# One fp4 quantizer for two token tiles, five split query blocks and shift halves on VectorE in an attention and FFN kernel

## The chip, the cores and the metric

One core of one Trainium2 chip. The metric is the device time of one launch in microseconds (us); lower is better. Engines are called PE (TensorE), DVE (VectorE), ACT (ScalarE), POOL (GpSimd) and SP (SyncE, whose queue issues the DMAs).

## What is computed

x has 8 batches of 1024 tokens of 128 numbers. A layer of latent attention with 8 heads is added to x, then a gated FFN whose inputs are quantized to fp4 in blocks of 16:

```python
x = x + _L0_attn_ref(_layernorm(x), ...)
x = x + _L0_ffn_ref(_layernorm(x), ...)

def _L0_attn_ref(h_t, ...):
    c_q, c_kv = h_t @ W_DQ + b_DQ, h_t @ W_DKV + b_DKV
    ...                                # q, k: 128 + 32 numbers a head; v: 128 a head, from c_kv
    attn = jax.nn.softmax(jnp.einsum('bhsd,bhtd->bhst', q, k) * scale, axis=-1)
    return jnp.einsum('bhst,bhtd->bhsd', attn, v_c) ... @ W_O + b_O

def fp4_quant_dequant(x):              # xb: blocks of 16 along the last dimension
    scale = jnp.maximum(jnp.max(jnp.abs(xb), -1, keepdims=True) / 6.0, 1e-12)
    xn = xb / scale
    return _GRID[jnp.searchsorted(_MID, jnp.abs(xn))] * jnp.sign(xn) * scale

def _L0_ffn_ref(x, w_gate, w_up, w_down):        # 128 -> 352 -> 128
    h = jax.nn.silu(fp4_linear(x, w_gate)) * fp4_linear(x, w_up)
    return fp4_linear(h, w_down)                 # fp4_linear quantizes both of its operands
```

## The kernel before

A batch b is 8 tiles of 128 tokens, and a head h of it takes 16 score products (u = 0 to 15, two halves of 512 queries for each of 8 key tiles). So 64 heads run one after the other (n = 8 b + h), each in eight steps d of two scores. Every engine has its own instruction list in program order, written out by hand in a function `batch`; engines meet only through semaphores.

Attention. In step d PE makes `score` for u = 2d and 2d + 1, and two `probe` products for a head that lies 24 products ahead; ACT makes exp of each score tile into `prob` (a ring of NRING = 6 tiles) and `above` of the first probe; DVE's `reduce_probe(d)` (`probe_max`) reduces both probes to the row maximum. When the eight maxima of the next head are there, PE turns them (`turn_max`, d = 5), ACT writes the negated high part (`shift_high`), DVE the low part (`shift_low`), SP copies both into two rows of the next head's query operand (`load_shift`).

The values are made in two ways. For the first NSPLIT = 6 blocks of 128 queries POOL subtracts the bf16 top of prob (`prob_lo`) and PE multiplies both parts in `split_values`, two 65-column products a block and key tile, 96 a head. The last two blocks go through `whole_values` in f32, four key tiles at a time (GROUP), 256 columns wide, then `move_context` (DVE), `turn_values` (PE) and `normalize_whole` (DVE). F_TILES says behind which step the tiles of `split_values` go; the last two tiles and half of the f32 ones lie in the next head's d = 0 and d = 1. An exp waits until both kinds of products have read the tile six places back.

FFN. It runs one batch behind the attention, one token tile a head, in stages that lie a head apart. With i = n - 8: tile i gets context, output product, residual and layernorm (`turn_context` to `normalize_x2`) and x is quantized to `xq` (stage 1); tile i - 1 goes through `turn_xq`, `gate_product`, `up_product`, tanh, `gate`, `up` and the first half of the gated row's quantizer (stage 2); tile i - 2 through the second half, `turn_hq`, `down_out`, `add_out`, store (stage 3). A `Quantizer` is nine DVE instructions (largest, scales, invert, divide, exponents, steps, add, subtract, store), each of which waits for the one before. `xquant` works on 128 columns, `hquant` on 352, in two chains whose parts lie between the eight reduces. After batch 7 a tail does the last 8 tiles without attention beside them.

## Time and profile before

| | |
|---|---|
| time, median of 3 runs | 1508.89 us (1508.43 to 1511.58) |
| the profiled execution | 1508.97 us |
| its span, first to last instruction | 1507.2 us |
| TensorE's mean granted clock | 0.944 of 2.4 GHz |
| instructions | 34396 |
| start, before the first batch | about 80 us |
| tail, after the last head | from about 1431 us |

Busy time is per engine and does not add up over them. PE's busy time counts the fill of a product as well, so starts of neighbouring products tell its rate better. Tables by stretch have: from and to, length, busy us and instructions of PE, PEld (weight loads), DVE, ACT and POOL (or of the one asked for), then the granted clock (1.00 is 2.4 GHz, 0.50 is 1.2), the DMA share and GB/s. A releaser behind a wait is the instruction that ended it.

### The profile page before, as it was taken

The numbers are of one execution on the slowest core, as the hardware profiler recorded it, in microseconds if no ns is written. First come the engines' busy times: TensorE is split into PE (matmuls) and PEld (weight loads), VectorE is DVE, ScalarE is ACT, GpSimd is POOL, SyncE is SP. The second block draws the span as 40 slices with busy tenths as digits, with TensorE's granted clock in tenths as the row PEclk, the third lists the DMA queues.
The fourth block names the chain that finished last, engine by engine and source line by source line (L and its number), as shares of the span: only waits on it lengthen the run. The fifth ranks groups of instructions, "written<-read, shape, count | busy, mean of one in ns | idle before, by whom it ended". The sixth has DMA issues, their size and how long they took to land.

```text
span 1507.2 us, 34396 instructions
## 1 busy us (share of the span) xinstructions
PE 1296.3 (86%) x11297; PEld 910.4 (60%) x11297; DVE 1202.5 (80%) x3475; ACT 1032.2 (68%) x2147; POOL 1038.9 (69%) x1695
## 2 busy tenths in 40 slices
PE   6588998889889888989888988989889898888875
PEld 4355565666566665656666665666656665666543
DVE  3265666889888888888888887988898888888787
ACT  3267777877678776877677766877768777777521
POOL 3067777767777777777778677777777677788810
PEclk7679999999999999999999999999999999999966
DMA  2210011101100111101111011101110011100000
GB/s 72 66 39 23 14 49 37 29 16 57 46 27 27 28 50 32 32 23 57 41 28 30 20 47 42 34 23 48 41 31 23 5 57 46 34 9 9 11 16 13
DMA packets 58665, 50.23 MB, mean 33 GB/s; under 512 B 15621, under 2 KB 43078, under 8 KB 58488
## 3 DMA queue, kind: packets, MB, share of 16 engines
q1 hardware_dynamic: 58488, 48.03, 11.3%
q8 instruction: 91, 1.49, 0.4%
q14 instruction: 86, 0.70, 0.2%
HBM read 10.04 MB, written 4.19 MB: 9 GB/s over the span
## 4 chain that ended last, share of the span: by engine, by line
DVE 45%; PE 33%; issue 11%; ACT 7%; POOL 2%; SPq 1%; DVEq 0%; DMA 0%; ACTq 0%; POOLq 0%
DVE pair_max L864 12%; PE values_ps L1324 6%; PE scores_ps L1296 6%; PE rowmax_ps L1280 4%; ACT above L622 4%; PE values_ps L1310 2%; PE values_ps L1312 2%; DVE quant_x L320 2%; DVE quant_x L326 2%; DVE hidden L936 2%; DVE xq L345 2%; DVE gated L930 2%; DVE quant_h L341 2%; DVE context L881 2%; DVE quant_h L308 2%
## 5 line engine op out<-in xcount | busy, mean ns | idle before, releaser
L564 POOL TENSOR_TENSOR prob_lo<-prob 128x256 f16<-128x256 f32 x1024 | 627.9, 633 | 379.7 <-ACT above L622 371.9
L672 ACT ACTIVATE prob<-scores_ps 128x512 f32<-128x512 f32 x1024 | 607.9, 601 | 168.2 <-PE scores_ps L1296 167.6
L864 DVE CUSTOM_DVE_ANT_0 pair_max<-rowmax_ps,above 128x512 f32<-128x512 f32 x512 | 351.9, 687 | 157.5 <-ACT above L622 139.2
L1296 PE MATMUL scores_ps<-cq,kk 100*128 100x512 f32 x1024 | 414.2, 471 | 30.6 <-ACT prob L672 27.2
L566 POOL TENSOR_TENSOR prob_lo<-prob 128x256 f16<-128x256 f32 x512 | 341.6, 667 | 4.5 <-ACT prob L672 4.5
L622 ACT ACTIVATE above<-rowmax_ps 128x512 f32<-128x512 f32 x512 | 304.6, 595 | 39.3 <-PE rowmax_ps L1280 38.9
L1280 PE MATMUL rowmax_ps<-kk,cq 98*128 98x512 f32 x512 | 219.2, 428 | 31.4 <-DVE row_max L864 31.1
L1310 PE MATMUL values_ps<-cval,prob 128*128 128x65 f16 x3072 | 235.5, 195 | 6.2 <-POOL prob_lo L566 4.9
L1310 PEld LDWEIGHTS values_ps<-cval,prob 128*128 128x128 bf16 x3072 | 212.9, 101 | 36.0 <-issue 18.5
L1312 PE MATMUL values_ps<-cval,prob_lo 128*128 128x65 f16 x3072 | 234.1, 195 | 0.0
L1296 PEld LDWEIGHTS scores_ps<-cq,kk 100*128 100x128 f32 x1024 | 176.8, 195 | 90.7 <-ACT prob L672 65.3
L1280 PE MATMUL rowmax_ps<-kk_diff,cq 98*128 98x512 f32 x512 | 210.9, 412 | 8.5 <-DMA kk_diff<-stage_hi 8.2
L1312 PEld LDWEIGHTS values_ps<-cval,prob_lo 128*128 128x128 f16 x3072 | 203.7, 99 | 6.1 <-issue 4.6
L1324 PE MATMUL values_ps<-prob,c_full 128*64 128x256 f32 x1024 | 144.3, 404 | 35.4 <-DVE context L898 35.4
L1280 PEld LDWEIGHTS rowmax_ps<-kk,cq 98*128 98x128 f32 x512 | 100.7, 197 | 91.5 <-DVE row_max L864 71.4
L1324 PEld LDWEIGHTS values_ps<-prob,c_full 128*64 128x64 f32 x1024 | 64.3, 141 | 108.1 <-DVE context L898 58.2
L1280 PEld LDWEIGHTS rowmax_ps<-kk_diff,cq 98*128 98x128 f32 x512 | 100.4, 196 | 27.2 <-issue 9.0
L547 POOL TENSOR_TENSOR rstd<-var_eps,minus_half 128x1 f32<-128x1 f32 x64 | 35.0, 546 | 44.8 <-DVE var_eps L919 44.8
L871 DVE SCALAR_TENSOR_TENSOR shift_lo<-miscA,shift_hi 8x128 fp32r<-8x128 f32 x64 | 17.8, 278 | 53.3 <-ACT shift_hi L636 53.2
L636 ACT ACTIVATE shift_hi<-miscA 8x128 fp32r<-8x128 f32 x64 | 17.0, 266 | 56.5 <-PE miscA L1285 55.9
L341 DVE TENSOR_TENSOR quant_h<-quant_h 128x352 f32<-128x352 f32 (+2 forms) x71 | 54.1, 762 | 0.1
L640 ACT COPY context_t<-miscB 128x256 f32<-128x256 f32 x56 | 20.9, 372 | 45.8 <-PE miscB L1336 45.8
(215 smaller groups left out, 2019.4 us busy)
## 6 DMA issues: line engine op xcount, KB each, us to landing
kk<-stage_hi SPq DMA_DIRECT2D x128, 66.0 KB
kk<-stage_hi SPq DMA_DIRECT2D x128, 64.0 KB
kk<-stage_lo SPq DMA_DIRECT2D x128, 64.0 KB
kk_diff<-stage_hi SPq DMA_DIRECT2D x64, 66.0 KB
x_in<-in_L_attn_h_t_dram SPq DMA_DIRECT2D x8, 512.0 KB, 4.5
x_res<-in_L_attn_h_t_dram SPq DMA_DIRECT2D x64, 64.0 KB, 1.9
out_dram<-y SPq DMA_DIRECT2D x64, 64.0 KB
cq<-cq SPq DMA_DIRECT2D x8, 392.0 KB
```

The source lines that it names most:

```text
L341: self.chain.mark(nc.vector.tensor_tensor(self.a, self.a, self.b, ALU.subtract))
L547: pool.tensor_tensor(rstd2[:, :], var_eps2[:, :], minus_half[:, 0:1], ALU.pow).then_inc(rstd2_ready, 1)
L564: pool.tensor_tensor(prob_lo[:, r, part], prob[:, r, part], prob_hi[:, r, part], ALU.subtract)
L566: pool.tensor_tensor(prob_lo[:, r, HALF:HALF + SPLIT], prob[:, NRING + r, 0:SPLIT], prob_hi[:, NRING + r, 0:SPLIT], ALU.subtract).then_inc ...
L622: nc.scalar.activation(above[:, j % 2, :], rowmax_ps[0][:, :], ACT.Relu).then_inc(above_ready, 1)
L672: nc.scalar.activation(prob[:, u % 2 * NRING + tile % NRING, :], scores_ps[u % 2][:, :], ACT.Exp).then_inc(prob_ready, 1)
L864: nc.vector.tensor_tensor_reduce(out=pair_max[:, :], in0=rowmax_ps[1][:, :], in1=above[:, j % 2, :], scale=1.0, scalar=LOWEST, op0=ALU.add ...
L1280: mm(rowmax_ps[second][:, :], cq[par][0][0:QK, j * P:(j + 1) * P], kk[h][0:QK, cols(1)] if second else kk_diff[h][:, :], start=True, stop= ...
L1296: mm(to[:, :], kk[h][:, t * P:(t + 1) * P], cq[par][h % 2][:, cols(half)], start=True, stop=True)\
L1310: mm(to, prob_hi[:, slot, at * P:(at + 1) * P], cval[par][:, t, 0:CW], start=(t == 0 and s == 0), stop=False, skip_group_check=True)
L1312: last = mm(to, prob_lo[:, r, s * P:(s + 1) * P], cval[par][:, t, 0:CW], start=False, stop=(t == NT - 1), skip_group_check=True)
L1324: mm(values_ps[1][k * FW:(k + 1) * FW, 0:HALF - SPLIT], c_full[par][:, t, :], prob[:, r, SPLIT:], start=(t < 2), stop=(t >= NT - 2)).then_ ...
```

## The change

NSPLIT becomes 5: `split_values` makes 80 products a head, `prob_lo`'s third part has 128 columns for 256, `whole_values` has 384 columns for 256 and goes in pairs of tiles, `turn_values` makes three products for two. The two quantizers become one over a buffer `wide` of 480 columns, x of tile i beside the gated row of tile i - 1; its store moves behind `reduce_probe(0)` of the next head. `turn_xq` moves from d = 0 to d = 1, and ACT's copy of it from u = 1 to u = 3. DVE splits the maxima before the turn instead of after it; ACT makes one copy of 16 rows; both shift DMAs wait for it alone. For h = 0 `turn_context` moves to d = 2. In the tail each pass makes `gate` and `up` of tile i - 1 first, then one chain for x of tile i and the gated row of tile i - 1, with one pass less.

```diff
-    GROUP = 4
-    NSPLIT = 6
+    NSPLIT = 5
     SPLIT = NSPLIT * P - HALF
-    F_TILES = {2: (0, 1), 4: (1, 3), 6: (3, 5), 7: (5, 6)}
+    F_TILES = {4: (0, 3), 7: (3, 6)}
+    P_TILES = {5: (0, 2), 6: (2, 4)}
+    P_TILES_NEXT = {1: (4, 6), 2: (6, 8)}
+    WIDE = D + I
...
+        wide = sb("wide", [P, WIDE])
+        wide_q = sb("wide_q", [P, WIDE])
+        x2n, hidden = wide[:, 0:D], wide[:, D:]
+        xq, hq = wide_q[:, 0:D], wide_q[:, D:]
...
-            def shift_high(n):
+            def copy_shift(n):
 
                 act.wait_ge(max_transposed, n + 1)
-                nc.scalar.mul(shift_hi[:, :], miscA[0:NT, 0:P], -1.0).then_inc(shift_ready, 1)
+                nc.scalar.copy(shift_rows[:, :], miscA[0:2 * NT, 0:P]).then_inc(shift_ready, 1)
...
-                        if u == 1 and in_stage(b, h, 2):
-                            copy_xq_t(i - 1, STEADY[2])
                         if u == 1 and kk_slot(b, h, 0):
                             kk_high(*kk_slot(b, h, 0))
-                        if u == 3 and in_stage(b, h, 1):
+                        if u == 3 and in_stage(b, h, 2):
+                            copy_xq_t(i - 1, STEADY[2])
+                        if u == (3 if h else 5) and in_stage(b, h, 1):
                             copy_context_t(i, STEADY[0])
...
-            def shift_low(n):
-
-                dve.wait_ge(shift_ready, 2 * n + 1)
-                nc.vector.scalar_tensor_tensor(out=shift_lo[:, :], in0=miscA[0:NT, 0:P], scalar=-1.0, in1=shift_hi[:, :],
-                                               op0=ALU.mult, op1=ALU.subtract).then_inc(shift_ready, 1)
+            def split_maxima(n, h):
+
+                dve.wait_ge(probe_reduced, NT * (n + 1))
+                high, low = shift_split[:, 0, :], shift_split[:, 1, :]
+                nc.vector.tensor_scalar(high, row_max[:, h % 2, :], -1.0, None, ALU.mult).then_inc(maxima_ready, 1)
+                dve.wait_ge(maxima_ready, 2 * n + 1)
+                nc.vector.scalar_tensor_tensor(out=low, in0=row_max[:, h % 2, :], scalar=-1.0, in1=high.bitcast(F32),
+                                               op0=ALU.mult, op1=ALU.subtract).then_inc(maxima_ready, 1)
...
+            def largest(i, q):
+
+                chain_q.begin(dve, i)
+                if q is not quantize_hidden:
+                    dve.wait_ge(x2n_ready, i + 1)
+                if q is not quantize_x:
+                    dve.wait_ge(hidden_ready, i)
+                q.largest()
+
+            def store_quantized(i, q):
+
+                chain_q.resume(dve, i, 8)
+                q.store().then_inc(quantized, 1)
+                chain_q.end()
...
-            xquant = Quantizer(chain_x, quant_x, x2n[:, :], xq[:, :])
-            hquant = Quantizer(chain_h2, quant_h, hidden[:, :], hq[:, :])
+            quantize_both = Quantizer(chain_q, quant, wide[:, :], wide_q[:, :])
+            quantize_x = Quantizer(chain_q, quant, x2n, xq)
+            quantize_hidden = Quantizer(chain_q, quant, hidden, hq)
...
                     reduce_probe(0)
-                    if s3:
-                        chain_h2.resume(dve, i - 2, 4)
-                        hquant.exponents()
-                        hquant.steps()
+                    if s2:
+                        store_quantized(i - 1, quantize_both if s3 else quantize_x)
...
                     reduce_probe(3)
+                    if before:
+                        move_context(n - 1)
                     if s1:
                         aggregate2()
-                    if s3:
-                        hquant.subtract()
+                    if not (last and h + 1 >= H):
+                        split_maxima(n + 1, h + 1)
...
                     reduce_probe(5)
-                    if not (last and h + 1 >= H):
-                        shift_low(n + 1)
                     if s1:
                         normalize_x2(h, i)
-                    if s2:
-                        largest_hidden(i - 1)
-                    if s1:
-                        xquant.largest()
-                        xquant.scales()
-                        xquant.invert()
-                    if s2:
-                        hquant.scales()
+                        largest(i, q)
+                        q.scales()
+                        q.invert()
...
                     if s1:
-                        xquant.add()
+                        q.divide()
+                        q.exponents()
+                        q.steps()
                     if weights:
                         wquant.add()
                     reduce_probe(7)
                     if s3:
                         add_out(*tile_of(b, h, 3), STEADY[6])
                     if s1:
-                        xquant.subtract()
-                        xquant.store().then_inc(xq_ready, 1)
-                        chain_x.end()
+                        q.add()
+                        q.subtract()
...
-            for k in range(NT + 2):
+            for k in range(NT + 1):
                 i = (B - 1) * NT + k
-                s1, s2, following = k < NT, k < NT + 1, k + 1 < NT
+                s1, following = k < NT, k + 1 < NT
+                q = quantize_both if s1 else quantize_hidden
                 if s1:
                     normalize_x2(k, i)
...
+                gate(i - 1, TAIL[3])
+                up(i - 1, TAIL[4])
+                largest(i, q)
                 if following:
                     front(k + 1)
...
+                q.scales()
                 if following:
+                    chain_v.wait()
                     aggregate2()
...
+                q.invert()
                 if following:
                     variance2(i + 1)
...
+                q.divide()
+                q.exponents()
+                q.steps()
                 add_out((i - 2) // NT, (i - 2) % NT, i - 2, TAIL[6])
...
+                q.add()
+                q.subtract()
+                store_quantized(i, q)
+            add_out(B - 1, NT - 1, B * NT - 1, TAIL[6])
...
                         if d == 1:
-                            if behind:
-                                whole_values(*behind, GROUP, before)
+                            if in_stage(b, h, 4):
+                                pe.wait_ge(y_ready, i - 2)
+                            if s2:
+                                turn_xq(i - 1, STEADY[2])
+                        if d == 2:
+                            if s1 and h == 0:
+                                turn_context(b - 1, h, nxt, STEADY[0])
+                            if s1 and h > 0:
+                                for k in range(2):
+                                    attention_out(i, STEADY[1], k)
+                        if d in P_TILES_NEXT and behind:
+                            whole_values(*behind, *P_TILES_NEXT[d], before)
+                        if d == 1:
                             if slots[0]:
                                 kk_read(*slots[0])
-                            if s1:
+                            if s1 and h > 0:
                                 turn_context(b - 1, h, nxt, STEADY[0])
...
+                        if d in P_TILES:
+                            whole_values(b, h, *P_TILES[d], par)
                         if d == 5:
-                            whole_values(b, h, 0, par)
                             if s2:
                                 pe.wait_ge(gated_ready, i)
                             if not (last and h + 1 >= H):
-                                turn_max(n + 1, h + 1)
+                                turn_max(n + 1)
```

In the tail PE's `turn_xq` moves from the end of a pass to the head of the next, in front of `turn_context`, `attention_out`, `gate_product` and `up_product`.

## Rows read from the trace of the kernel before

**Rows 1.** The page: busy shares, and the chain that ended last by engine.

```profile
PE 1296.3 (86%) x11297; PEld 910.4 (60%) x11297; DVE 1202.5 (80%) x3475; ACT 1032.2 (68%) x2147; POOL 1038.9 (69%) x1695
...
DVE 45%; PE 33%; issue 11%; ACT 7%; POOL 2%; SPq 1%; DVEq 0%; DMA 0%; ACTq 0%; POOLq 0%
```

**Rows 2.** Busy by stretch: d = 0, 2, 5 of one head; last, the eight steps' sum.

```profile
1351.12:1354.76 3.64, 2.30 (x35) 1.52 (x32) 3.54 (x10) 1.86 (x5) 3.38 (x6) 1.00 0.14 40
...
1357.08:1358.91 1.83, 1.83 (x22) 1.65 (x22) 1.79 (x6) 1.54 (x4) 1.74 (x5) 1.00 0.00 0
...
1363.37:1366.64 3.27, 2.54 (x23) 1.50 (x19) 2.31 (x8) 1.62 (x4) 3.27 (x7) 1.00 0.02 5
sum 19.70, PE 17.54 PEld 12.62 DVE 17.17 ACT 14.41 POOL 16.10; mean PE 2.19 PEld 1.58 DVE 2.15 ACT 1.80 POOL 2.01
```

**Rows 3.** Waits, 250 to 1250 us: total us, times, longest us.

```profile
DVE shift_lo L871 <- ACT shift_hi L636: 39.3, 41, 1.1
...
PE values_ps L1324 <- DVE context L898: 29.4, 46, 0.9
PE miscA L1349 <- DVE xq L345: 27.2, 47, 0.8
...
PE rowmax_ps L1280 <- DVE row_max L864: 22.6, 52, 0.9
...
PE miscB L1336 <- DVE context L881: 8.3, 5, 1.7
```

**Rows 4.** DVE busy on quant_x alone: a head, then a tail pass.

```profile
1346.90:1366.59 19.69, 4.02 (x9) 1.00 0.03 9
...
1473.90:1480.80 6.90, 2.19 (x9) 0.65 0.03 10
```

**Rows 5.** The same for quant_h.

```profile
1346.90:1366.59 19.69, 4.53 (x9) 1.00 0.03 9
...
1473.90:1480.80 6.90, 3.64 (x10) 0.65 0.03 10
```

**Rows 6.** Timeline, PE, d = 6 and 7: start us, us.

```profile
1347.97 0.21 PE L1310 MATMUL values_ps<-cval,prob 128*128 128x65 f16 x1
...
1348.71 1.07 PE L1296 MATMUL scores_ps<-cq,kk 100*128 100x512 f32 x2
...
1350.09 0.83 PE L1367 MATMUL miscA<-wdown_t,hq_t 128*128 128x128 f32 x6
```

**Rows 7.** Chain of work in order of time, b = 0: start us, us, what.

```profile
221.77 1.01 PE values_ps L1324 x8
...
229.00 0.37 PE values_ps L1330 x4
...
230.09 0.55 PE scores_ps L1296 x2
230.63 0.46 PE rowmax_ps L1280 x2
```

**Rows 8.** Timeline, DVE, d = 5.

```profile
1347.20 0.28 DVE L871 SCALAR_TENSOR_TENSOR shift_lo<-miscA,shift_hi 8x128 fp32r<-8x128 f32 x1 [1.06 <-ACT shift_hi L636]
```

**Rows 9.** Busy by stretch: a head of b = 0, a head with key work.

```profile
214.32:232.35 18.03, 16.67 (x163) 11.34 (x162) 12.08 (x32) 15.04 (x33) 14.90 (x25) 1.00 0.18 50
...
379.45:402.48 23.03, 20.32 (x175) 14.27 (x174) 18.65 (x51) 15.68 (x33) 15.84 (x27) 0.93 0.18 50
```

**Rows 10.** Chain in order of time, tail.

```profile
1463.29 0.48 PE scores_ps L1349
...
1465.93 1.17 PE miscB L1353 x2
...
1470.58 0.29 DVE y L947
...
1484.52 0.29 DVE y L947
```

**Rows 11.** Busy by stretch, tail.

```profile
1450.00:1502.00 52.00, 34.96 (x129) 22.85 (x128) 46.94 (x171) 10.45 (x33) 4.76 (x9) 0.70 0.05 16
```

145 lines of the change are left out of this document (41 added, 104 removed).

## The prediction

> **What bounds the kernel now.** I read the page's shares first [rows 1]. The reader is to see that no engine is full: PE shows 86%, DVE 80%, ACT 68%, POOL 69%, and the chain that ended last is shared between DVE (45%) and PE (33%). So the end is set by two engines that hand work to each other, and the question is what one head (one h of one b: eight steps d, each with two scores, two probes, one reduce_probe) costs.
>
> Next the table by stretch of one undisturbed head of the last batch, cut at the first score of each step [rows 2]. The head takes 19.70 us, DVE is busy in 17.17 of them. The steps are unequal: d = 2 takes 1.83 us, but d = 0 takes 3.64 with PE busy in only 2.30, and d = 5 takes 3.27 with PE busy in 2.54. DVE is nearly full in d = 0 (3.54 of 3.64). The waits name both places [rows 3]: over 46.5 heads PE waited 27.2 us for the store of xq (turn_xq, d = 0), 29.4 us for the last product of normalize_whole (whole_values, d = 5) and 22.6 us for row_max; DVE in turn waited 39.3 us for ScalarE's shift_hi, which hangs on the same whole_values through turn_max. DVE being late makes PE late, and PE makes DVE wait: 0.58 + 0.63 + 0.49 = 1.7 us of PE a head and 0.85 us of DVE.
>
> **The quantizers.** Two chains of nine instructions become one over 480 columns. In that head the nine on x (128 columns) are busy 4.02 us, the nine on the gated row (352 columns) 4.53 us; in the tail, where POOL is nearly idle, 2.19 and 3.64 us [rows 4, 5]. So the width costs (3.64 - 2.19) / 224 = 6.5 ns a column over nine instructions, and 480 columns cost 3.64 + 0.83 = 4.5 us undisturbed. What the head adds is 8.55 - 5.83 = 2.7 us over 18 instructions, and it is not in proportion to width: x's narrow ones take more of it (1.8 us) than the wide ones (0.9). If it goes by instruction, nine instructions keep 1.35 and the merged chain costs 5.85 us, 2.7 less than 8.55. Bounds: all of it stays (7.2 us, 1.35 less) or only the wide ones' part does (5.4, 3.2 less). I take 2.7.
> SBUF — State Buffer, section Who interferes with whom, of the Trainium skill says that VectorE and GpSimd take a shared port pair as an exclusive lock for a whole instruction, so that the loser waits until the other is done. That is a cost by instruction and would give the 2.7. Perfetto Trace Analysis (the Trainium skill), section Optimizing Scalar/DVE Operations, speaks the other way: it has a fixed overhead of about 60 ns for a VectorE instruction on SBUF, and nine fewer would by that alone be an estimated 0.54 us a head. The trace shows more than that even without POOL: 5.83 against 4.5 in the tail.
>
> **PE's share of the fifth and sixth query block.** With NSPLIT 5, 16 of 96 small value matmuls go. Twenty-four of them start within 0.74 us [rows 6], 0.031 each by the start of the first and that of the scores behind the last: -0.5 us. The f32 products get 384 columns instead of 256: eight passes (four tiles) take 1.01 us, twice a head [rows 7], so 2.02 x 1.5 = 3.03: +1.0. turn_values goes from two to three products, of 0.37 us for two: +0.2. Two more entries into f32 work: 0 to 0.2 each by the difference of a first and a later pass; I take 0. PE gains about 0.7 us of work a head (0.5 to 1.1), on an engine on the path. The ring holds: with tiles 0 to 2 read at d = 4, 3 to 5 at d = 7 and the f32 pairs at 5, 6, 1, 2, each exp finds the tile six back already read.
> POOL's third subtract shrinks from 256 to 128 columns, eight a head, and context's reduce and product by a sixth; move_context grows by half. POOL waited for above_ready anyway, so this is worth nothing in itself; DVE's three cancel within 0.1 us.
>
> **Shift halves.** DVE's wait for shift_hi (1.06 us in this head) with its 0.28 us subtract goes [rows 8]; two instructions on 8 columns come, each no dearer than that subtract, and a pause between them: between 0.2 and 0.6 us, I take 0.35. They wait for DVE's own reduce only. ScalarE's copy stays where it was, both DMAs are issued together; what is queued behind the copy (copy_hq_t, the next exp) is as before.
>
> **The moved handover.** xq is no longer stored at the end of the head but behind reduce_probe(0) of the next, and turned at d = 1. Behind reduce_probe(7) DVE has y, add and subtract, then the reduce and the store: 0.28 + 0.85 + 0.85 + 0.7 + 0.85 = 3.5 us, and before them r7's own 0.7: 4.2. (0.85 is a full-width two-input instruction's part of the chain's 5.85, if five such take 4.2 and the four light ones the rest; y is taken like the shift subtract.) PE has from d = 7's probes to d = 1's turn: down_out 0.8 [rows 6], 30 matmuls 0.9, d = 0's scores and probes 1.0 [rows 7], 20 matmuls 0.6, d = 1's 1.0, together 4.3. They meet within about 0.3 us, so a wait of some 0.5 us stays (latency of the turn included) where d = 0 had 3.64 - 2.30 = 1.3. Behind turn_xq on PE stand the f32 pair and turn_context, behind copy_xq_t on ScalarE the exp of d = 2. With b's first head turn_context goes to d = 2: the 8.3 us of [rows 3] (five times up to 1.7) go.
>
> **One head, summed.** New steps from PE's work: d0 1.85 (not under the 1.8 that exp, above, exp need), d1 2.1, d2 2.15, d3 2.2, d4 2.5, d5 2.25, d6 1.8, d7 2.7 = 17.55, plus 0.5 at xq and 0.3 elsewhere = 18.4: -1.3 us. DVE: 17.2 - 2.7 - 0.28 + 0.35 = 14.5, no longer next. PE is next, then ScalarE (14.4).
> Heads with key work run 23 us and show the clock at 0.93 [rows 9]: part of the head at 1.2 instead of 2.4 GHz behind the idle stretch at d = 0. Two heads a batch, about 1 us each if the gap closes; with turn_context together -12 us. The eight heads of b = 0 have no chain to merge (18.03 us with DVE at 12.08 [rows 9]) and get only PE's part: +3.
>
> **The tail.** Here the change costs. Before, x's and the gated row's chains alternate and every product for tile i - 1 is made while DVE works on tile i: two tiles in 13.94 us, DVE busy 46.94 of 52 us [rows 10, 11]. After, gate(i - 1) needs xq(i - 1) from the last instruction of the pass before. PE's path from the turn of xq over context's turn and the output product to the end of the gate product lasts from 1463.29 to 1467.10 us, 3.8 us at the slow clock (the tail's mean is 0.70); with tanh of 352 columns taken at 0.5 us, 4.3 us in which DVE has one instruction to do. Then DVE alone: gate, up, the merged chain one behind the other, residual, statistics, y: 4.5 + 0.3 of pauses + 2.0 = 6.8. 11.0 a pass instead of 6.97, +4.0 for seven passes, less 2 us for a pass fewer and a shorter last one: +27 at the slow clock, +16 at the full one (2.8 instead of 4.3). I take +24.
>
> **Sum.** 55 x -1.3 = -71.5; -12; +3; +24: -56.5. The profiled execution took 1508.97 (span 1507.2 and 1.8 around it), 0.1 over the median of 1508.89: 1452.
>
> **Rivals.** (A) Contention goes by width: the chain saves only 1.35 and DVE is late at xq by 1.3 us more, since add, subtract and store carry most of it; a head gains 0.7: -38 - 8 + 3 + 24 = 1490. For it: the wide nine too are dearer in the head than in the tail. Against: the narrow nine gain twice as much by the quiet, 1.8 us against 0.9. Chance 0.22. (B) All waits go and so does the slow clock: head at 17.7, tail +20: 55 x -2.0 - 15 + 3 + 20 = 1407. Against: DVE and PE meet within 0.3 us at xq. Chance 0.18. (C) Slower: PE is the bound already, DVE's freed time turns into DVE idle, and PE's +0.7 and the tail are all that is left: 64 x 0.7 + 24 gives up to 1578. It decides from the point where a head falls by less than (24 + 3) / 55 = 0.5 us. For it: PE at 89% busy in the steady part; against: that busy time counts fill, and d = 2 shows 1.83 where nothing waits. Chance 0.08, with 1515 its likeliest end. (D) The merged chain starts late since it waits for hidden as well as x2n, and gains and losses cancel: 0.02 for no change.
> Forecast: 0.50, its own range 1432 to 1475.
>
> **Chances and range.** Faster needs more than 0.2% (3 us, about what a measurement of this kernel can tell from none): forecast, A and B, 0.90; within 0.2% 0.02; slower 0.08. The range takes in A with its upper end 1503 and half of B: 1410 to 1503.
>
> **What would show it.** Right: no wait of DVE for ScalarE's shift; nine rows of 480 columns, together 5.5 to 6.2 us a head; PE's wait for xq under 0.6 us a head and that for context L898 near nothing; a plain last-batch head of 18 to 18.8 us; clock rows of 1.00 in all heads; tail passes of 9.5 to 11 us. Wrong: the merged chain over 7 us (A), PE's wait for xq over 1 us, ScalarE's prob waiting for PE in heads that are no shorter (C), a tail pass near 7.

## The result, and the profile after

| | before | changed kernel |
|---|---|---|
| median | 1510.24 us (1508.43 to 1514.42, 4 runs) | 1495.64 us (1494.09 to 1499.34, 4 runs) |
| span of the profiled execution | 1507.2 us | 1497.4 us |
| first event to the ninth head's shift copy | 232.3 | 231.9 |
| from there to the last head's shift copy (55 heads) | 1174.6, 21.36 a head | 1138.4, 20.70 a head |
| from there to the end | 100.3 | 127.1 |

The ratio is 0.9903, 95% interval 0.9874 to 0.9932: faster by 14.6 us, where 57 were forecast. The rows of the table are from the two profiled executions, and that of the changed kernel is the slowest of its four, so the two spans differ by 9.8 us only. The 55 heads gave 36.2 us back, where the prediction had 83.5 (71.5 and 12), and the end took 26.8 more, where it had 24. So all of what is missing is missing in the heads, 47 us. Of all executions in this document one, the longest of run 6's ten, is in a slower state; run 6 gives its median with and without it.

The page of the changed kernel, to be read against [rows 1]:

```profile
PE 1341.1 (90%) x10401; PEld 869.8 (58%) x10401; DVE 1099.4 (73%) x2972; ACT 1022.3 (68%) x2147; POOL 942.2 (63%) x1695
...
PE 48%; DVE 32%; issue 10%; ACT 7%; POOL 2%; SPq 1%; DVEq 0%; ACTq 0%; DMA 0%; POOLq 0%
```

DVE fell from 80 to 73% and its share of the chain from 45 to 32%; PE rose from 86 to 90% and from 33 to 48%. Busy by stretch, one of the four quarters of the steady part (columns as in [rows 2]):

```profile
1000.00:1250.00 250.00, 235.29 (x1907) 154.39 (x1902) 198.54 (x526) 186.14 (x391) 173.21 (x312) 1.00 0.13 38
```

The clock is 1.00 in all four quarters (of the levels 1.2 and 2.4 GHz, only the upper one; before, the four quarters showed 0.98 to 0.99). That is worth more than the difference of 0.02 suggests. In the kernel before the clock falls eleven times between the ninth head's shift copy and the last one's, in the changed kernel never. Two heads of the kernel before in the same place of their batch, with a fall and without:

```profile
378.07:401.09 23.02, 20.31 (x173) 14.27 (x173) 18.58 (x51) 15.60 (x33) 15.83 (x27) 0.93 0.18 50
549.56:571.06 21.50, 18.78 (x173) 13.15 (x173) 18.55 (x51) 15.45 (x33) 15.84 (x27) 1.00 0.17 47
```

A fall costs 1.5 us here. Eleven of them make an estimated 16 of the 36.2 us that the heads gave back; the other 20 are 0.37 us a head.

A plain head of the last batch, and the tail:

```profile
1331.80:1351.16 19.36, 18.58 (x158) 12.21 (x157) 15.31 (x42) 14.41 (x30) 14.54 (x27) 1.00 0.03 8
1390.00:1497.00 107.00, 59.00 (x217) 39.13 (x217) 61.74 (x159) 14.81 (x46) 12.68 (x18) 0.61 0.04 12
```

The head takes 19.36 us (19.70 before, 18.4 forecast). PE is busy in 18.58 of them against 17.53 in the same kind of head before, DVE in 15.31 against 17.17. The waits from 250 to 1250 us, as in [rows 3]:

```profile
ACT prob L675 <- PE scores_ps L1269: 157.6, 256, 2.0
DVE pair_max L866 <- ACT above L625: 155.9, 233, 1.8
...
PE miscA L1322 <- DVE wide_q L348: 17.3, 47, 0.6
...
PE values_ps L1297 <- DVE context L903: 14.4, 47, 0.7
```

DVE's wait for ScalarE's shift is gone. PE's wait for the quantizer's store is 17.3 / 47 = 0.37 us a head (forecast 0.5), that for context 0.31 (forecast near nothing). But DVE now waits 155.9 us for ScalarE's `above` (69.4 before) and ScalarE 157.6 us for scores (120.0 before). Of the 1.86 us of work that DVE saved in the plain head it spends 1.5 in waiting in the same head. The nine quantizer instructions, as in [rows 4, 5], in that head and in a pass of the tail (whose window cuts off the first of the nine):

```profile
1331.80:1351.16 19.36, 5.66 (x9) 1.00 0.03 8
1424.90:1435.10 10.20, 4.05 (x9) 0.67 0.04 13
```

5.66 us in the head, where 5.85 were forecast and 8.55 stood before.

**Where a plain head's time goes.** The chain of work over that head in order of time (start, us, what), which shows what no share of busy time shows:

```profile
1333.35 0.61 ACT above L625
...
1334.09 0.69 DVE pair_max L866
...
1339.61 0.96 DVE wide_q L348
...
1340.70 0.30 PE miscA L1322
1341.00 0.80 PE values_ps L1297 x4
...
1342.16 0.47 PE scores_ps L1269 x2
...
1343.55 0.80 PE values_ps L1297 x4
...
1347.43 0.59 ACT above L625
...
1348.16 0.69 DVE pair_max L866
...
1350.04 0.27 DVE context L903
...
1350.36 0.87 PE values_ps L1297 x4
```

The head is a loop in two stretches. Behind the last product of `normalize_whole` (context, 1330.68) PE and ScalarE have the chain for 3.1 us, up to `above`. Then DVE has it, nearly without a gap, from reduce_probe(6) at 1334.09 to the end of the store of wide_q (1340.57). Then PE takes over: turn of xq, four f32 passes, turn of context, scores and probes of d = 2, four more f32 passes, those of d = 3, gate and up, until `above` lets DVE go on at 1348.16 with the last 2.1 us up to the next context. DVE's own rows (start, us, instruction, idle before) show the two marks and the idle time between them:

```profile
1330.68 0.26 DVE L903 TENSOR_TENSOR context<-values_ps,row_sum_inv 128x96 f32<-128x96 f32 x1
...
1339.52 1.03 DVE L348 TENSOR_TENSOR wide_q<-quant 128x480 f32<-128x480 f32 x1
...
1343.70 0.69 DVE L866 CUSTOM_DVE_ANT_0 pair_max<-rowmax_ps,above 128x512 f32<-128x512 f32 x1 [1.57 <-ACT above L625]
...
1350.04 0.26 DVE L903 TENSOR_TENSOR context<-values_ps,row_sum_inv 128x96 f32<-128x96 f32 x1
```

Context ends at 1330.94, wide_q at 1340.55, context again at 1350.30: **9.61 us of which DVE sets the pace in most, and 9.75 of which PE does**. No engine is the bound of a plain head; each is that of the larger part of one half. Below they are called DVE's half and PE's half. The same two marks in a plain head of every kernel (end of the last product of `normalize_whole`, end of the store that `turn_xq` waits for; in the kernels with the old quantizers that is the store of xq):

| kernel | context to store | store to context | head |
|---|---|---|---|
| before | 8.24 | 11.46 | 19.70 |
| before_five | 7.80 | 11.61 | 19.41 |
| changed kernel | 9.61 | 9.75 | 19.36 |
| six_blocks | 9.79 | 9.27 | 19.06 |
| xq_behind_pair | 9.61 | 9.40 | 19.01 |
| narrow_subtract | 9.37 | 9.75 | 19.12 |
| no_low_products | 9.69 | 9.75 | 19.44 |
| two_edits | 9.60 | 9.43 | 19.03 |
| three_edits | 9.79 | 8.94 | 18.73 |

The names are those of the experiments below.

**The other heads.** The heads of the other batches also hold key work, the projections of keys, queries and values for the next batch; the plain heads of the last batch have none. Between the same marks over all heads from 9 to 61 DVE's half has a mean of 10.35 us (8.24 before) and PE's half 10.43 (13.15 before): 2.1 longer and 2.7 shorter. The heads aren't alike. Without the falls of the clock, from one context mark to the next, the stretch that begins in h = 4 went from 21.39 to 22.15 us and that of h = 5 from 20.35 to 21.70, while that of h = 6 went from 21.50 to 20.15 and that of h = 7 from 22.34 to 20.08. In h = 4 the first half of the loop lasts 11.6 us, and the chain of work has PE in it first:

```profile
665.84 0.87 PE values_ps L1297 x4
...
673.06 0.25 PE rowmax_ps L1252
...
673.33 0.68 DVE pair_max L866
```

From 665.84 to 673.31 PE has the chain alone, with the key work, the scores and the small products, and DVE gets it for the last 4 us. So the names of the halves hold for the plain heads; here PE sets the pace for most of both.

### The profile page after: what moved, and what is told of

It reads as the page before. It is cut to its first block, busy times and chain, and to the rows that moved or that the text cites. A ratio compares the mean times of both kernels' runs of the same rounds, so it can differ in the third digit from the quotient of the medians.

```text
span 1497.4 us, 32151 instructions
## 1 busy us (share of the span) xinstructions
PE 1341.1 (90%) x10401; PEld 869.8 (58%) x10401; DVE 1099.4 (73%) x2972; ACT 1022.3 (68%) x2147; POOL 942.2 (63%) x1695
## 4 chain that ended last, share of the span: by engine, by line
PE 48%; DVE 32%; issue 10%; ACT 7%; POOL 2%; SPq 1%; DVEq 0%; ACTq 0%; DMA 0%; POOLq 0%
PE values_ps L1297 11%; DVE pair_max L866 9%; PE scores_ps L1269 9%; PE rowmax_ps L1252 7%; ACT above L625 4%; DVE wide_q L348 3%; DVE quant L323 3%; DVE quant L339 3%; PE miscA L1326 2%; DVE wide L940 2%; PE miscB L1329 2%; DVE quant L329 2%; DVE gated L934 2%; PE miscB L1316 2%; PE miscB L1309 1%
## 5 line engine op out<-in xcount | busy, mean ns | idle before, releaser
L567 POOL TENSOR_TENSOR prob_lo<-prob 128x256 f16<-128x256 f32 x1024 | 632.3, 638 | 441.4 <-ACT above L625 438.3
L866 DVE CUSTOM_DVE_ANT_0 pair_max<-rowmax_ps,above 128x512 f32<-128x512 f32 x512 | 351.9, 687 | 242.6 <-ACT above L625 231.9
L569 POOL TENSOR_TENSOR prob_lo<-prob 128x128 f16<-128x128 f32 x512 | 241.6, 472 | 4.5 <-ACT prob L675 4.5
L1297 PE MATMUL values_ps<-prob,c_full 128*64 128x384 f32 x1024 | 223.2, 515 | 16.2 <-DVE context L903 16.2
L1283 PE MATMUL values_ps<-cval,prob 128*128 128x65 f16 x2560 | 183.6, 194 | 7.7 <-POOL prob_lo L569 7.2
L1283 PEld LDWEIGHTS values_ps<-cval,prob 128*128 128x128 bf16 x2560 | 170.8, 100 | 31.6 <-issue 18.9
L1285 PE MATMUL values_ps<-cval,prob_lo 128*128 128x65 f16 x2560 | 182.4, 194 | 0.0
L1303 PEld LDWEIGHTS values_ps<-both_halves,ctx_t 128*128 128x128 f32 x384 | 52.0, 195 | 9.8 <-DVE ctx_t L893 4.2
L348 DVE TENSOR_TENSOR wide_q<-quant 128x480 f32<-128x480 f32 (+2 forms) x65 | 56.5, 869 | 0.3
L344 DVE TENSOR_TENSOR quant<-quant 128x480 f32<-128x480 f32 (+3 forms) x72 | 54.5, 757 | 2.2
L323 DVE TENSOR_TENSOR quant<-wide,quant 128x480 f32<-128x480 f32 (+2 forms) x65 | 55.2, 850 | 0.5
```

The lines of the kernel that those rows point to most:

```text
L323: self.chain.mark(nc.vector.tensor_tensor(self.blocks(self.a), self.src, self.spread(self.inv), ALU.mult))
L348: return nc.vector.tensor_tensor(self.dst, self.blocks(self.a), self.spread(self.scale), ALU.mult)
L567: pool.tensor_tensor(prob_lo[:, r, part], prob[:, r, part], prob_hi[:, r, part], ALU.subtract)
L569: pool.tensor_tensor(prob_lo[:, r, HALF:HALF + SPLIT], prob[:, NRING + r, 0:SPLIT], prob_hi[:, NRING + r, 0:SPLIT], ALU.subtract).then_inc ...
L866: nc.vector.tensor_tensor_reduce(out=pair_max[:, :], in0=rowmax_ps[1][:, :], in1=above[:, j % 2, :], scale=1.0, scalar=LOWEST, op0=ALU.add ...
L1283: mm(to, prob_hi[:, slot, at * P:(at + 1) * P], cval[par][:, t, 0:CW], start=(t == 0 and s == 0), stop=False, skip_group_check=True)
```

## The experiments

Twelve kernels, each timed 4 to 10 times beside the kernel before, whose medians in the three sessions were 1509.07 (runs 1 to 4), 1507.15 (5 to 8) and 1509.05 us (9 to 12). So a difference of 2 us between kernels of two sessions isn't told from none. Lines of a diff that are left out are marked by three dots.

**1. Six blocks in the changed kernel.**

```diff
-    NSPLIT = 5
+    NSPLIT = 6
```

> The changed kernel with six split query blocks again (NSPLIT = 6: 96 small value products a head and 256 f32 columns, still in pairs of tiles at the new places). Theory P (after the change PE's own work sets the head: it is busy in 18.58 of 19.36 us of a plain head): the f32 block costs PE about 0.7 to 1.05 us a head, so this runs 45 to 65 us under the changed kernel, near 1440. Theory H (the late store of xq at d = 1 sets the head): the five blocks cost little on the path, this is within 10 us of the changed kernel's 1496.

1489.93 us, ratio 0.9884 [0.985, 0.9918], 5.7 us under the changed kernel. The fifth-block split is not what ate the gain, but it costs: PE's half of the loop falls from 9.75 to 9.27 us, and PE's busy time of such a head from 18.58 to 18.01. The 55 heads take 10.1 us less in its profiled execution, and the end 4.8 more.

**2. Five blocks in the kernel before.** The same line the other way round.

> The kernel before with five split blocks alone (NSPLIT = 5, groups of four tiles, nothing else). P: in the kernel before PE's work and its waits for DVE add up, so 0.7 us a head more of PE work shows in full or nearly: +30 to +50 us over 1509. Theory D (DVE sets the head before): PE has 2.2 us of waiting a head to put it in, so within 10 us of 1509.

1501.25 us, 0.9945 [0.9924, 0.9966]: faster by 8, within theory D's 10 us but not for its reason. In a plain head DVE's stretch is 0.44 us shorter (7.80 against 8.24) and PE's only 0.15 longer. In other places of the batch the same edit costs (h = 4: 21.95 us against 21.39, h = 2: 21.70 against 21.30). What makes the kernel faster is the clock: one fall in the 55 heads where the kernel before has eleven, some 15 us, while the 55 heads together are 10.0 us shorter; its ten executions show a granted clock of 0.957 to 0.964, those of the kernel before beside it 0.941 to 0.953. At an equal clock, by this estimate, five blocks would cost a few us here too. PE's busy time of a plain head is 18.10, 0.57 more than before.

**3. The turn of xq behind the first f32 pair.**

```diff
                         if d == 1:
-                            if in_stage(b, h, 4):
-                                pe.wait_ge(y_ready, i - 2)
-                            if s2:
-                                turn_xq(i - 1, STEADY[2])
...
                         if d in P_TILES_NEXT and behind:
                             whole_values(*behind, *P_TILES_NEXT[d], before)
                         if d == 1:
+                            if in_stage(b, h, 4):
+                                pe.wait_ge(y_ready, i - 2)
+                            if s2:
+                                turn_xq(i - 1, STEADY[2])
```

> The changed kernel with one move on PE: turn_xq (and its wait for y) behind the f32 pair of d = 1 instead of in front of it, so that PE does 0.8 us of its own work while DVE stores xq. H: the wait of 0.54 us a head goes, for 55 heads 25 to 30 us less than the changed kernel. P: it too is PE time, but ScalarE's copies come later by 0.5 us, so 10 to 30 us less. If ScalarE were the bound, no gain.

1487.93 us, 0.9873 [0.9831, 0.9914], 7.7 less than the changed kernel; PE's half falls by 0.35 us, about what PE had waited there (0.37 on the mean; 0.54 in the head shown above). In other places the head gained less, 7.9 us in all 55. The f32 pair of 0.87 us can lie inside the wait instead of behind it.

**4. The old tail.** The changed kernel with before's tail: two chains over the two parts of `wide`, interleaved, and `turn_xq` at the end of a pass.

```diff
-                gate(i - 1, TAIL[3])
-                up(i - 1, TAIL[4])
-                largest(i, q)
...
+                if s1:
+                    xquant.largest()
+                if s3:
+                    hquant.exponents()
+                if s1:
+                    xquant.scales()
+                if s3:
+                    hquant.steps()
...
```

> The changed kernel with the tail of before: in the last eight tiles x and the gated row have chains of their own again (on parts of the same buffers), interleaved by hand, with xq stored in the middle of a pass. If the serial handover in the tail is what costs there (passes of 11.16 us against 6.97), this runs 24 to 30 us under the changed kernel, near 1469. If the tail's time lay elsewhere (slow clock, the longer last head), 0 to 10 us.

1467.04 us, 0.9729 [0.9695, 0.9762]: 28.6 less than the changed kernel, with the heads unchanged at 20.70. A pass of the changed tail in its chain of work, [rows 10] being the one before:

```profile
1424.86 0.29 DVE x L911
...
1429.79 0.47 PE scores_ps L1322
...
1430.73 0.38 ACT context_t L643
...
1431.25 1.19 PE rowmax_ps L1316 x4
1432.44 1.17 PE miscB L1326 x2
1433.61 1.19 PE miscA L1329 x2
...
1434.83 0.53 DVE wide L940
...
1436.02 0.29 DVE x L911
```

From one residual (x, 1424.86) to the next 11.16 us (11.0 forecast, 6.97 before). From the end of the store at 1429.75 to 1434.80 DVE has nothing on the chain: turn of xq, context's turn and copy, output product, gate and up, with a granted clock of 0.50, the lower level, all through.

**5. The shift part alone in the kernel before.**

```diff
-                nc.scalar.mul(shift_hi[:, :], miscA[0:NT, 0:P], -1.0).then_inc(shift_ready, 1)
+                nc.scalar.copy(shift_rows[:, :], miscA[0:2 * NT, 0:P]).then_inc(shift_ready, 1)
...
                     reduce_probe(3)
                     if s1:
                         aggregate2()
+                    if not (last and h + 1 >= H):
+                        split_maxima(n + 1, h + 1)
...
                     reduce_probe(5)
-                    if not (last and h + 1 >= H):
-                        shift_low(n + 1)
```

> The kernel before with the shift part alone: DVE splits the maxima into two parts right after its reduce and in front of PE's turn, ScalarE makes one copy of 16 rows. Theory W (DVE's wait of 0.85 us a head for ScalarE's shift_hi was on the path): a head gets 0.5 to 0.8 us shorter, 30 to 45 us under 1509. Theory S (that wait only took up slack which PE's work leaves in this stretch anyway): within 10 us of 1509.

1523.93 us, 1.0101 [1.0066, 1.0137]: slower by 15 us, though it takes away a wait of 39.3 us [rows 3]. Both theories missed. Its waits, 250 to 1250 us:

```profile
PE values_ps L1329 <- DVE context L902: 32.7, 45, 0.9
```

PE's wait for context grew (29.4 before). The two new instructions are dearer here than in the changed kernel (shortest, median and longest of 64 in ns; there the medians are 366 and 168):

```profile
L873 DVE TENSOR_SCALAR shift_split<-row_max x64: 166/448/480, 76.4 to 1418.2; 128x8 fp32r<-128x8 f32 x64
L875 DVE SCALAR_TENSOR_TENSOR shift_split<-row_max,shift_split x64: 168/532/536, 76.6 to 1418.7; 128x8 fp32r<-128x8 f32 x64
```

From the start of the first to the end of the second it is 1.01 us, and in a plain head the stretch from the store to context, in which they stand, grew from 11.46 to 12.27. A part of the loss is the clock's: fifteen falls in the 55 heads against eleven, some 6 of the 17.6 us that the heads grew by. Run 11 asks whether the place is the cause.

**6. Without the products of prob_lo.** Half of `split_values` (40 of 80 products a head) is left out, so the low parts of the values are missing from the output.

```diff
-                        mm(to, prob_hi[:, slot, at * P:(at + 1) * P], cval[par][:, t, 0:CW], start=(t == 0 and s == 0),
-                           stop=False, skip_group_check=True)
-                        last = mm(to, prob_lo[:, r, s * P:(s + 1) * P], cval[par][:, t, 0:CW], start=False,
-                                  stop=(t == NT - 1), skip_group_check=True)
+                        last = mm(to, prob_hi[:, slot, at * P:(at + 1) * P], cval[par][:, t, 0:CW], start=(t == 0 and s == 0),
+                                  stop=(t == NT - 1), skip_group_check=True)
```

> The changed kernel without the products of the low parts of prob (40 of 80 small value products a head are left out, so the values lose their low part; everything else, POOL's subtracts and all waits too, stays). By their starts 31 ns apart these 40 are 1.24 us of PE a head. P (PE's work sets the head): 64 x 1.24 = 79 us less than the changed kernel. H (the hand-overs in each step set it, and PE's work counts only in steps where nothing else is late): less than half of that, 15 to 40 us less.

1508.69 us (1492.94 to 1515.56, 10 runs; 1505.29 without the longest), 1.0009 [0.9974, 1.0044]: not faster than the kernel before, and slower than the changed one. The profiled execution is the fastest of the ten. Two plain heads in a row, by stretch:

```profile
1302.11:1321.55 19.44, 17.52 (x117) 11.00 (x116) 15.32 (x42) 14.39 (x30) 14.74 (x27) 1.00 0.03 9
1321.55:1342.49 20.94, 19.01 (x117) 11.72 (x116) 15.32 (x42) 14.60 (x31) 14.73 (x27) 0.92 0.03 8
```

In the first PE has 1.06 us less to do than in the changed kernel (17.52 against 18.58) and the head is as long, 19.44. The PE rows around d = 0 and d = 1 show where the time went:

```profile
1307.60 0.49 PE L1252 MATMUL rowmax_ps<-kk,cq 98*128 98x512 f32 x1 [0.23 <-DVE row_max L866]
...
1309.96 0.49 PE L1252 MATMUL rowmax_ps<-kk,cq 98*128 98x512 f32 x1 [0.65 <-DVE row_max L866]
1310.79 0.30 PE L1320 MATMUL miscA<-ident,wide_q 128*128 128x128 f32 x1 [0.33 <-DVE wide_q L348]
```

PE comes earlier and waits for DVE: 0.23, 0.65 and 0.33 us. And DVE's two marks:

```profile
1300.69 0.26 DVE L903 TENSOR_TENSOR context<-values_ps,row_sum_inv 128x96 f32<-128x96 f32 x1
...
1309.83 0.81 DVE L348 TENSOR_TENSOR wide_q<-quant 128x480 f32<-128x480 f32 x1
...
1320.13 0.26 DVE L903 TENSOR_TENSOR context<-values_ps,row_sum_inv 128x96 f32<-128x96 f32 x1
```

9.69 and 9.75 us, as in the changed kernel. The products that were taken out lie behind d = 4, d = 7 and d = 0, all beside work of DVE. In the second head the granted clock is 0.92, part of it at the lower level, and it takes 1.5 us more. The profiled execution, 1492.94 us, has four such falls in the 55 heads at a mean clock of 0.943; the executions of 1512 to 1516 us show 0.926 to 0.930, and those of the changed kernel 0.946 to 0.955. So it is the clock that puts this kernel's median 10 to 13 us above the changed one.

The products weren't free everywhere. In h = 4, where PE has the chain in the first half, the stretch fell from 22.15 to 21.77 us, and the ninth head's shift copy comes at 218.4 us instead of 231.9. In b = 0 DVE has little to do, so PE's work counts, and there the clock did better than in the changed kernel (1.00 from 95 to 218 us, where the changed kernel has two falls); how the 13.5 us divide between the two is not shown.

**7. The quantizer's subtract on 8 of 480 columns.** The rounding step of the other 472 columns is left out.

```diff
-                self.chain.mark(nc.vector.tensor_tensor(self.a, self.a, self.b, ALU.subtract))
+                n = 8 if self.chain is chain_q else self.a.shape[1]
+                self.chain.mark(nc.vector.tensor_tensor(self.a[:, :n], self.a[:, :n], self.b[:, :n], ALU.subtract))
```

> The changed kernel with the subtract of the token quantizer cut to 8 of 480 columns (so xq and hq are wrong), which takes about 0.5 us of DVE out of the stretch between reduce_probe(7) and the store of xq, and none elsewhere. H (DVE's unbroken run from reduce_probe(6) to the store sets that stretch): 0.35 to 0.54 us a head, 20 to 30 us less than the changed kernel, PE's wait for xq nearly gone. P or ScalarE as the bound: under 10 us, most of it in the tail (8 x 0.6).

1478.92 us, 0.98 [0.9766, 0.9834], 16.7 under the changed kernel. Less DVE work in DVE's half is a gain (9.37 against 9.61 us in a plain head), 14.5 us in the 55 heads and 5.0 behind them. The engine with 73% on the page was on the path where this work stood; in run 6 the one with 90% was not in the plain head.

**8. Runs 1, 3 and 4 together.**

```diff
-    NSPLIT = 5
+    NSPLIT = 6
...
+            xquant = Quantizer(tail_x, part_x, x2n, xq)
+            hquant = Quantizer(tail_h, part_h, hidden, hq)
...
```

> The changed kernel with six blocks, turn_xq behind the f32 pair and the tail of before together. The three alone gave 5.7, 7.7 and 28.6 us; if they add up, 1495.6 - 42 = 1454. If six blocks and the later turn win the same time, about 1460.

1444.56 us (1441.48 to 1446.79), 0.9579 [0.9547, 0.9611], faster than both kernels, and 10 us below the 1454 that the three gains make when added. Its plain head:

```profile
1287.13:1305.86 18.73, 18.10 (x171) 12.51 (x170) 15.92 (x42) 14.29 (x30) 16.45 (x27) 1.00 0.03 9
```

PE idles 0.63 us of 18.73.

**9. The changed kernel with the shift halves as before.** Run 5's diff undone in the changed kernel.

```diff
-                    if not (last and h + 1 >= H):
-                        split_maxima(n + 1, h + 1)
...
                     reduce_probe(5)
+                    if not (last and h + 1 >= H):
+                        shift_low(n + 1)
```

> The changed kernel with the shift halves made as before: PE turns the eight maxima, ScalarE writes the high part, VectorE subtracts the low part behind reduce_probe(5). The split ahead of the turn made the kernel before slower by some 15 us. Theory L (the two split instructions stand in VectorE's list where it is late, in this kernel too, since it runs without a gap from reduce_probe(6) to the next head's d = 1 and waits for above after that): here they stand in the part where VectorE now waits for above (157 us over 46 heads), so they should cost less than in the kernel before: this kernel gains 0 to 6 us, 1492. Theory F (forecast's own: VectorE's wait for ScalarE's shift was worth more than the split costs): this kernel loses 20 to 40 us, 1525, with a wait of VectorE for ScalarE's shift of 0.5 us a head or more in its rows. Theory E (the early split costs what it did before): 1480.

1497.74 us, 0.9927 [0.9903, 0.9951], 2 us above the changed kernel, whose own range (1494.09 to 1499.34) holds it. The wait is back:

```profile
DVE shift_lo L872 <- ACT shift_hi L638: 18.7, 42, 0.6
```

18.7 us, and the plain head still takes 19.36 (19.32 to 19.37): a wait that costs nothing there.

**10. Run 8 with the shift halves as before.** The diff of run 9 on the kernel of run 8, its ScalarE part:

```diff
-                nc.scalar.copy(shift_rows[:, :], miscA[0:2 * NT, 0:P]).then_inc(shift_ready, 1)
+                nc.scalar.mul(shift_hi[:, :], miscA[0:NT, 0:P], -1.0).then_inc(shift_ready, 1)
```

> The kernel with six blocks, the turn of xq behind the f32 pair and the old tail, which took 1444.6 us, with the shift halves made as before in addition. What is left of the change is the merged quantizer over 480 columns, its store moved over the head's end, and the two-tile groups. Theory L: within 6 us of 1444. Theory F: 1465 to 1485. Theory E: 1430.

1446.45 us, 0.9602 [0.9574, 0.963], 1.9 above run 8, no more than the sessions differ by. What is left of the change is the merged quantizer with its moved store and the f32 groups of two tiles, and it is worth 62.6 us against the kernel before of its session. Its 55 heads have no fall of the clock, so some 16 of the 62.6 are the clock's.

**11. The shift part in the kernel before, split behind normalize_whole.** The diff is against run 5.

```diff
-                    if not (last and h + 1 >= H):
-                        split_maxima(n + 1, h + 1)
...
                     if before:
                         normalize_whole(*before)
+                    if not (last and h + 1 >= H):
+                        split_maxima(n + 1, h + 1)
```

> The kernel before with the shift part alone once more, but the two split instructions stand behind normalize_whole, right ahead of reduce_probe(5), where PE's whole_values (2.0 us for its two halves, a half behind each) still lies between them and the turn; behind reduce_probe(3) the same edit took 1523.9 us against 1507.2. If their place is the cause (they push normalize_whole and with it PE's whole_values back by 0.5 us in a stretch where VectorE is on the path), this takes 1500 to 1508, no slower than the kernel before, and PE's wait for context (L902) falls back from 32.7 to about 29 us over 250 to 1250. If it is something else of the part (one copy of 16 rows, both DMAs behind it, the high part on VectorE at all), it stays at 1518 to 1525.

1511.32 us, 1.0016 [0.9991, 1.0041]. Of the 15 us of run 5 some 2 are left, and the clock falls eleven times as in the kernel before; PE's wait for context is 29.2 us over the same stretch (32.7 in run 5). So most of run 5's loss hung on the place of two instructions on 8 columns, by way of the chain and of the clock. They also run shorter here, 0.80 us from the start of the first to the end of the second. Whether the remaining 2 us belong to the single copy was not tried, and they are within the noise.

**12. Run 8 with five blocks.** The diff is against run 8.

```diff
-    NSPLIT = 6
+    NSPLIT = 5
```

> The changed kernel with five blocks kept, the turn of xq behind the f32 pair and the old tail. With six blocks this took 1444.6. The single edits were worth 5.7 (six blocks), 7.7 (turn of xq) and 28.6 us (tail), 42 together, and the three at once 51. If PE's f32 work for the sixth block costs in this mix what it did alone, this kernel takes 1450 to 1453; if six blocks pay only once the turn of xq is out of the way (they were worth 15), 1458 to 1462; if nothing, 1445.

1457.25 us, 0.9673 [0.9642, 0.9704]. With the old tail and the turn of xq out of the way, the f32 block costs 12.7 us (5.7 in run 1).

**The ladder.** Below the first step neighbouring kernels differ in one thing. The second and third steps are across two sessions, so they are uncertain by 2 us:

| step | from | to | us |
|---|---|---|---|
| merged quantizer, its store behind reduce_probe(0), f32 pairs | before 1509.05 | four_edits 1446.45 | -62.6 |
| shift halves split on DVE | 1446.45 | three_edits 1444.56 | -1.9 |
| five blocks for six | 1444.56 | two_edits 1457.25 | +12.7 |
| turn of xq ahead of the f32 pair | 1457.25 | old_tail 1467.04 | +9.8 |
| the new tail | 1467.04 | changed kernel 1495.64 | +28.6 |

## Why the prediction was right and wrong

The sign held, and the time lies in the range; the size of the gain did not: 14.6 us instead of 57. The step that failed is the sum of one head, 55 x -1.3: it took PE's work in a head as 17.55 us, where 18.58 were measured, and held DVE to be off the path.

**The quantizers: right.** 5.66 us for 5.85. The undisturbed cost was put at 4.5; the tail shows 4.05 and the first instruction's 0.65, less 0.04 that its window holds: 4.66. Four rows of the tail against three of the head:

```profile
1424.29 0.65 DVE L311 TENSOR_REDUCE quant<-wide 128x30 f32<-128x480 f32 x1
...
1425.96 0.66 DVE L323 TENSOR_TENSOR quant<-wide,quant 128x480 f32<-128x480 f32 x1
...
1429.08 0.66 DVE L348 TENSOR_TENSOR wide_q<-quant 128x480 f32<-128x480 f32 x1
1429.66 0.34 DVE L928 TENSOR_SCALAR wide<-x,mean_var,rstd 128x128 f32<-128x128 f32 x1
```

```profile
1331.92 0.65 DVE L928 TENSOR_SCALAR wide<-x,mean_var,rstd 128x128 f32<-128x128 f32 x1
1332.61 0.66 DVE L311 TENSOR_REDUCE quant<-wide 128x30 f32<-128x480 f32 x1
...
1334.71 1.08 DVE L323 TENSOR_TENSOR quant<-wide,quant 128x480 f32<-128x480 f32 x1
```

The subtle part is that the width did not set the surplus: x2n, 128 columns, takes 0.65 in the head and 0.34 in the tail; divide 1.08 and 0.66, the store 1.03 (above, among DVE's marks) and 0.66; the reduce 0.65 to 0.66 in both. SBUF — State Buffer of the Trainium skill, section Who interferes with whom, has it that a VectorE instruction with two SBUF inputs contends with a GpSimd instruction that reads SBUF, and that a reduce never does on this chip; divide and store on the one side and the reduce on the other agree. The x2n row, with one tensor as input, is slower too, and no run asks why. Its rival in the prediction, a fixed cost of some 60 ns an instruction (Perfetto Trace Analysis in the Trainium skill, section Optimizing Scalar/DVE Operations), is below what the tail shows: 5.83 - 4.66 = 1.17 us for nine instructions fewer, 0.13 each. The same section says that the profiled latency is about twice its figure, which agrees with 0.13.

**PE's f32 block: mis-sized.** +0.7 was taken (0.5 to 1.1), busy time shows 18.58 - 17.53 = +1.05. Runs 1 and 2 both put 0.57 of it on the block itself (18.58 - 18.01 and 18.10 - 17.53). The other 0.48 came with the regrouping into pairs and the other moves, which no run separates; of these the prediction had set the regrouping to nothing ("Two more entries into f32 work: 0 to 0.2 each ... I take 0"); four groups of 0.80 to 0.87 us make 3.3, where 3.03 were taken.

**The moved handover: its wait right, its step wrong.** The wait for the store was 0.37 us (0.5 forecast). But d = 1 lasted 3.38 us from score to score (1338.54 to 1341.92), where 2.1 + 0.5 were taken. Everything behind `turn_xq` on PE, the f32 pair, context's turn, the next scores, is on the path once DVE's store is late; run 3 gained 7.7 us by moving one group inside the wait, and in the ladder it is 9.8.

**One head, summed: the step that failed.** The eight step lengths came from PE's work alone and made 17.55 us. By the prediction's own terms PE was busy 17.54 + 0.7 = 18.24 us in such a head, so the sum of the steps was below its own engine's work, and with the 0.8 of waits it should have read 19.04 instead of 18.4: 35 us of the 47 that are missing (55 x 0.64). With the 18.58 that were measured and 0.78 of idle time it is the 19.36 of the rows, so the waits were right in size and PE's work was the term mis-sized. The sentence behind it failed too: "DVE: ... 14.5, no longer next. PE is next". It compares the engines' sums and takes the largest. The chain shows a loop of two halves that add up, DVE's 9.61 and PE's 9.75, and the change moved the border: the store of the merged chain comes 1.4 us later behind context (9.61 against 8.24), and PE's half became 1.7 us shorter (9.75 against 11.46). Only the difference, 0.34 us, is the head's gain. The mean of the 55 is 0.66, of which the clock made 0.29 and the rest is 0.37. DVE itself was busy 15.31 us, where 14.5 were forecast.

**The clock: right, and more than forecast.** It rose to 1.00 in the heads. The prediction had 12 us for it and `turn_context`; the falls that went are an estimated 16. So the 55 x -1.3 alone came out as 55 x -0.37 and holds all of what is missing.

**Shift halves: the working stands, its value was nothing.** The wait of 39.3 us went, and runs 9 and 10 show that it was worth 2 us at most. DVE's half begins with a hop over PE and ScalarE (context at 1350.04, whole_values at 1350.36, and in the same place a head earlier `above` at 1333.35, reduce_probe(6) at 1334.09), and the wait for the shift lay inside that hop: in run 5, which takes it away, the half still lasts 8.24 us in a plain head. Run 5 shows more: with the old quantizers the same edit costs 15 us, since the two added instructions, 1.01 us there, stand ahead of `normalize_whole`, for which PE waits. In the changed kernel they take 0.57 us, where 0.35 were forecast.

**The tail: right, b = 0: not borne out.** The end took +26.8 for +24 (28.6 by run 4), and the mechanism is the one forecast: 11.16 us a pass for 11.0. The start up to the ninth head's shift copy came out at -0.4 us for +3, with one execution of each; run 4, the same kernel up to there, has 228.9 against 231.9, so a cost of 3 us is neither shown nor excluded.

**The rivals.** (A), 1490 us, came nearest in time but for another reason: the chain did save 2.9 us. (C) had the symptom named as its sign, DVE's freed time turned into DVE's waiting (155.9 us for 69.4) with ScalarE waiting longer for PE, and the plain head fell by less than its mark of 0.5 us (0.34; 0.66 on the mean, 0.37 without the clock). Its mechanism holds in part: in the plain head run 6 refutes it, as 1.06 us less work for PE gave no time, but in h = 4 PE is on the path in both halves.

## What to carry to other kernels

When two engines hand work to each other in a loop, cut the loop at the handovers and add the stretches; don't compare the engines' busy sums. Price an edit by the half it falls into: two small DVE instructions cost 15 us in one place and 2 in another, 1.06 us of PE work a head was free where it lay beside DVE, and one f32 block cost 5.7 us in one mix and 12.7 in another. Mark the stretches in every kind of head: the plain one, easiest to read, gained 0.34 us, others lost 0.8 to 1.4 or gained more than 2. And count the falls of the clock before giving a gain to the chain: they were 16 of 36 us here and all of run 2's gain. Before merging two chains that feed each other across a handover, look at the places where nothing runs beside them (here the tail): there the interleaving was worth 28.6 us, twice what the whole change gained.

## What the runs showed of the hardware

- Taking matmuls away can cost time: in run 6 a plain head with 19.01 us of PE work in 20.94 ran at a mean clock of 0.92, the one ahead of it at 1.00 in 19.44, and the kernel's median lies 10 to 13 us over the one with the matmuls in.
- More TensorE work can save time by the same way: in run 2 a plain head has 0.57 us more of it, and the clock fell once in 55 heads, where it falls eleven times in the kernel before.
- The surplus of VectorE's instructions beside a busy GpSimd doesn't go by columns: 0.65 - 0.34 = 0.31 us for x2n's 128 columns, 1.03 - 0.66 = 0.37 for the store's 480.
- The same VectorE instruction on 8 columns takes 0.17 or 0.53 us by its place in the list: the low part of the split has a median of 168 ns in the changed kernel and 532 in run 5.
